# Attention values of all eight batches as fp32 column-tiled products, without 16-bit parts, and a new order ahead of the main loop

## Chip, cores and metric

The kernel runs on one core of one Trainium2 chip. The metric is the device time of one execution in microseconds (us), the median over several runs. The profile is one execution of its own. The engines are named as the profile names them: PE (TensorE), DVE (VectorE), ACT (ScalarE), POOL (GpSimd), SP (SyncE, which only issues DMAs here).

## What is computed

One transformer layer in fp32: cross-attention with 16 heads of width 8 over a context of 64 rows, and then a gated feed-forward whose 8 experts are summed.

```python
# x (8, 256, 128), ctx (8, 64, 64); HEADS = 16, D_K = 8
def layer(x, ctx):
    h = layernorm(x)
    q, k, v = h @ Wq + bq, ctx @ Wk + bk, ctx @ Wv + bv      # split into 16 heads of 8
    attn = softmax(einsum('bhqd,bhkd->bhqk', q, k) / sqrt(8))
    x = x + concat(einsum('bhqk,bhkd->bhqd', attn, v)) @ Wo + bo
    h = layernorm(x)
    return x + sum(silu(h @ Wg[e]) * (h @ Wu[e]) @ Wd[e] for e in range(8))   # FFN = 512
```

## The kernel before

Two batches (512 rows of x) are a chunk, so there are four chunks (`NC = 4`, `CB = 2`). All engines have their instructions written out in order by hand, each in its own function under `nc.Block()`; semaphores (`wait_ge`, `then_inc`) tie them together, and nothing is reordered by a scheduler.

The program has a front and a main loop.

- The main loop runs over `c` (chunk) and `k` (32 steps a chunk: 8 experts times 4 slices of 128 hidden units), plus four half steps at the end. A step is gate, up and down of one slice. Each is a product of fp16 parts: the weights and the rows are split into a high and a low fp16 part, and three 128x512 matmuls (high·high, low·high, high·low: lines L1216, L1217, L1220) make one fp32-like product. So a step has nine matmuls of 512 columns on PE. ACT computes silu or tanh (L649, L651) and the high part `hh` (L658), DVE multiplies (L941, or L944 and L948), POOL makes the low part `hl` (L471). During the first chunk ACT and DVE also convert the expert weights to fp16 parts (`weight_high` L593, `weight_low` L819).
- The attention of the next chunk's two batches is woven into the steps of the current chunk: `pieces(c, k)` gives, for a step, which stage `s` of which batch comes then. Stages 0 to 3 are the scores and row maxima of four head groups `r`, 4 to 8 bring the maxima into the operands (`max_high`, `max_low` L362, `maxima_T` L1066, `shift_rows`), 9 to 12 are the shifted scores (L1072) and their exponentials (`exps` L571), 15 is the product with the values (`values`), 17 the output projection (`project` L1098), 18 to 21 the second layernorm.
- The front does the same for the two batches of the first chunk (there `exps` is L569), takes the keys, queries and values of the other chunks as far as they are needed, and computes power-of-two scales: `weight_gram` (L1111) multiplies the weights with themselves to bound their norms, twelve times eight matmuls, and `weight_norms`, `weight_norms_all` and `factors` turn the result into `wscale` (L904), for which `weight_high` and with it the main loop wait.

The probabilities `prob` come out of ACT in fp32, 128 partitions (two halves of 64 keys) by four head groups by 512. Before the product with the values they are split as well: ACT makes the high part with `high_part` (L577), POOL the low part with `prob_low` (L368). For the first two batches the values are split into three bf16 parts (`value_high`, `value_low` on POOL, L393 to L403), for the other six into two fp16 parts (`scaled_value_parts`, L412 and L414, in steps 1 to 4 of the first chunk). `values(b)` then has 48 + 16 = 64 small matmuls for a batch of the first chunk and 24 + 16 = 40 for every other: each has 32 output columns (one of four column tiles of the array, `ps[32 * r:32 * r + 32, ...]`) and 256 moving columns, and the tile `r` changes with every matmul. The last 16 are against ones and give the sums of the softmax. `norm_out(b)` (DVE, L788 and L791 or L793) divides, `project(b)` follows.

Of the kernel before, what the change touches and what calls it, by code (L numbers as in the profile page):

```python
# [6 lines left out]
F32 = mybir.dt.float32  # L7
# [7 lines left out]
P = 128  # L15
# [8 lines left out]
def build(nc, x, ctx_in, Wq, bq, Wk, bk, Wv, bv, Wo, bo, Wg, Wu, Wd, out):  # L24
# [19 lines left out]
    with ExitStack() as es:  # L44
# [56 lines left out]
        v_part = [sb(f"v_part{n}", [P, CB, PAIRS, 32], BF16) for n in range(3)]  # L101
        v_part16 = [sb(f"v_part16_{n}", [P, B - CB, PAIRS, 32], F16) for n in range(2)]
        wv_s = sb("wv_s", [DC + 1, D])
        v_ones = sb("v_ones", [P, 2, 32], BF16)
# [5 lines left out]
        p_hi = sb("p_hi", [P, R, 2 * LQ], F16)  # L110
        p_lo = sb("p_lo", [P, R, 2 * LQ], F16)
# [25 lines left out]
        def p_part(parts, b, r):  # L137

            if b == 1:
                return (hh, hl)[parts][r][:, :]  # L140
            return (p_hi, p_lo)[parts][:, r, :]
# [4 lines left out]
        v_sb = y_sb[0][:, :].rearrange("p (b r d) -> p b r d", b=B, r=PAIRS)  # L146
        v_res = y_sb[1][:, :].rearrange("p (b r d) -> p b r d", b=B, r=PAIRS)
# [8 lines left out]
        KR_BANK = (4, 7, 0, 6)  # L156
# [5 lines left out]
        XT_BANK = (None, 6, SH_BANK, SH_BANK)  # L162
# [59 lines left out]
        s_v1, s_vr, s_v2, s_v3 = sem("v_part1"), sem("v_residue"), sem("v_part2"), sem("v_part3")  # L222
# [7 lines left out]
        s_st_ps, s_p, s_ph, s_pl = sem("shifted_in_psum"), sem("prob_ready"), sem("prob_hi"), sem("prob_lo")  # L230
# [92 lines left out]
        def _(pool):  # L323
# [62 lines left out]
            def value_block(tile, b0, b1, j, a, c0):  # L386
                return tile[LK * j:LK * j + LK, b0:b1, :, :].rearrange("p b (g a) c -> p (b g) a c", a=2)[:, :, a, c0:c0 + DH]

            def value_high(h, b0, b1, j, a):
                n, c0 = 4 * h + 2 * j + a, 16 * a + DH * j  # L390
                if n > 0:
                    pool.wait_ge(s_v3, n)
                pool.tensor_copy(value_block(v_part[0], b0, b1, j, a, c0), value_block(v_sb, b0, b1, j, a, 0)).then_inc(s_v1, 1)  # L393
                pool.wait_ge(s_v1, n + 1)
                pool.tensor_tensor(value_block(v_res, b0, b1, j, a, 0), value_block(v_sb, b0, b1, j, a, 0),
                                   value_block(v_part[0], b0, b1, j, a, c0), ALU.subtract).then_inc(s_vr, 1)

            def value_low(h, b0, b1, j, a):
                n, c0 = 4 * h + 2 * j + a, 16 * a + DH * j
                pool.wait_ge(s_vr, n + 1)  # L400
                pool.tensor_copy(value_block(v_part[1], b0, b1, j, a, c0), value_block(v_res, b0, b1, j, a, 0)).then_inc(s_v2, 1)
                pool.wait_ge(s_v2, n + 1)
                pool.tensor_tensor(value_block(v_part[2], b0, b1, j, a, c0), value_block(v_res, b0, b1, j, a, 0),  # L403
                                   value_block(v_part[1], b0, b1, j, a, c0), ALU.subtract).then_inc(s_v3, 1)

            def clear(n):
                part = v_part[n] if n < 3 else v_part16[n - 3]
                pool.memset(part[:, :, :, :].rearrange("p b r c -> p (b r c)").bitcast(F32), 0.0).then_inc(s_vz, 1)
# [9 lines left out]
            def attention(b, s):  # L418
                if s == 4:
                    max_low(b)  # L420
                if 9 <= s < 13:
                    prob_low(b, s - 9)
# [930 lines left out]
```

## Time and profile before

| | us |
|---|---|
| median of 3 runs | 346.19 |
| lowest, highest | 345.2, 347.48 |
| the profiled execution, its own time | 346.38 |
| its span, first to last instruction | 344.3 |
| outside the span | 2.08 |
| PE busy | 321.4 |
| ACT busy | 252.0 |
| POOL busy | 237.6 |
| DVE busy | 232.8 |

A busy PE is not a PE at its peak: matmuls are pipelined, and the profile gives each its time from start to end, which overlaps the next. The pace of PE is read from the starts of rows that follow each other. "Idle before" is time in which an engine did nothing ahead of an instruction, with the engine whose signal ended it.

### The profile page before, as it was taken

What the parts mean: (1) busy time and instruction counts of PE and PEld (TensorE: products, weight loads), DVE (VectorE), ACT (ScalarE), POOL (GpSimd) and SP (SyncE); (2) the same over time, 40 slices, a digit from 0 to 9 for tenths busy, and PEclk for the clock granted to TensorE, in tenths of its full rate; (3) what the DMA queues carried; (4) which work ended last, traced back from release to release, by engine and by line L of the source; (5) the groups of instructions that cost most, each with busy time, mean ns of one, the idle gap of its engine ahead of it and who ended that gap; (6) DMA issues with size and microseconds to landing.
All of it is one profiled execution on the core that took longest, in us unless ns stands there. A gap on an engine that the chain in (4) does not pass through costs nothing.

```text
span 344.3 us, 5892 instructions
## 1 busy us (share of the span) xinstructions
PE 321.4 (93%) x1986; PEld 169.0 (49%) x1986; DVE 232.8 (68%) x409; ACT 252.0 (73%) x463; POOL 237.6 (69%) x273
## 2 busy tenths in 40 slices
PE   6897889997989999998999999999999999999995
PEld 5676744443534435453554344444544444444464
DVE  6998889977987755655749778776846434334334
ACT  5676676799989586599876665699985776565674
POOL 6886738979786675669885774568785765655663
PEclk9989999999999999999999999999999999999999
DMA  2995010000001100000001000000000000000000
GB/s 71 314 351 170 17 31 0 2 0 0 4 5 20 34 0 2 31 0 2 2 11 37 12 2 0 30 3 0 3 0 2 0 0 32 0 1 3 0 0 32
DMA packets 14882, 10.54 MB, mean 31 GB/s; under 512 B 3842, under 2 KB 12804, under 8 KB 14852
## 3 DMA queue, kind: packets, MB, share of 16 engines
q1 hardware_dynamic: 14852, 10.17, 9.9%
q8 instruction: 16, 0.26, 0.3%
q14 instruction: 14, 0.11, 0.1%
HBM read 7.74 MB, written 1.05 MB: 26 GB/s over the span
## 4 chain that ended last, share of the span: by engine, by line
PE 46%; DVE 15%; ACT 14%; POOL 12%; issue 9%; SPq 1%; DMA 1%; POOLq 0%; ACTq 0%; DVEq 0%
PE ps L1220 13%; PE ps L1216 13%; PE ps L1217 13%; POOL hl L471 7%; ACT hh L658 4%; POOL p_lo L368 3%; DVE w L819 3%; ACT sg L651 2%; DVE nmax L772 2%; ACT sg L649 2%; DVE r_sum L788 1%; ACT w L593 1%; DVE h L941 1%; ACT q_op L557 1%; DVE gated L944 1%
## 5 line engine op out<-in xcount | busy, mean ns | idle before, releaser
L471 POOL TENSOR_TENSOR hl<-h,hh 128x512 f16<-128x512 f32 (+1 forms) x131 | 148.9, 1139 | 90.2 <-ACT hh L658 89.2
L1216 PE MATMUL ps<-xh,w 128*128 128x512 f16 (+1 forms) x264 | 98.5, 373 | 3.2 <-DVE w L819 2.3
L941 DVE SCALAR_TENSOR_TENSOR h<-ps,fac,sg 128x512 f32<-128x512 f32 (+1 forms) x80 | 57.5, 722 | 62.3 <-ACT sg L649 61.7
L1217 PE MATMUL ps<-xh,w 128*128 128x512 f16 (+1 forms) x264 | 98.4, 373 | 0.0
L1220 PE MATMUL ps<-xl,w 128*128 128x512 f16 (+1 forms) x264 | 98.3, 373 | 0.0
L658 ACT CAST hh<-h 128x512 f16<-128x512 f32 (+1 forms) x132 | 79.0, 598 | 6.1 <-DVE h L941 2.9
L649 ACT ACTIVATE sg<-ps,fac 128x512 f32<-128x512 f32 (+1 forms) x80 | 53.2, 665 | 41.0 <-PE ps L1220 40.8
L944 DVE SCALAR_TENSOR_TENSOR gated<-sg,ps 128x512 f32<-128x512 f32 x52 | 35.5, 683 | 23.3 <-ACT sg L651 23.1
L1220 PE MATMUL ps<-hl,w 128*128 128x512 f16 (+1 forms) x132 | 49.2, 373 | 1.4 <-POOL hl L471 1.4
L1216 PE MATMUL ps<-hh,w 128*128 128x512 f16 (+1 forms) x132 | 49.2, 373 | 0.0
L1217 PE MATMUL ps<-hh,w 128*128 128x512 f16 (+1 forms) x132 | 49.1, 372 | 0.0
L1216 PEld LDWEIGHTS ps<-xh,w 128*128 128x128 f16 x264 | 25.8, 98 | 37.6 <-DVE w L819 5.2
L651 ACT ACTIVATE sg<-ps,fac 128x512 f32<-128x512 f32 x52 | 35.5, 683 | 10.6 <-PE ps L1220 10.1
L1220 PEld LDWEIGHTS ps<-xl,w 128*128 128x128 f16 x264 | 25.8, 98 | 29.4
L948 DVE SCALAR_TENSOR_TENSOR h<-ps,gated 128x512 f32<-128x512 f32 x52 | 36.0, 692 | 5.8 <-DVE gated L944 0.5
L1217 PEld LDWEIGHTS ps<-xh,w 128*128 128x128 f16 x264 | 25.8, 98 | 27.5
L368 POOL TENSOR_TENSOR p_lo<-prob,p_hi 128x512 f16<-128x512 f32 x28 | 33.7, 1209 | 0.0
L819 DVE SCALAR_TENSOR_TENSOR w<-w,wscale 128x512 f16<-128x512 f32 x24 | 26.9, 1122 | 9.7 <-ACT w L593 9.6
L1220 PEld LDWEIGHTS ps<-hl,w 128*128 128x128 f16 x132 | 12.9, 97 | 17.9 <-POOL hl L471 3.4
L772 DVE TENSOR_REDUCE nmax<-ps 128x8 f32<-128x512 f32 (+1 forms) x28 | 21.0, 757 | 0.1
L571 ACT ACTIVATE prob<-ps,steps 128x512 f32<-128x512 f32 x24 | 16.3, 680 | 2.5 <-PE ps L1072 2.5
L577 ACT CAST p_hi<-prob 128x512 f16<-128x512 f32 x28 | 17.3, 618 | 0.9
(189 smaller groups left out, 373.9 us busy)
## 6 DMA issues: line engine op xcount, KB each, us to landing
w<-in_L_ffn_Wg SPq DMA_DIRECT2D x4, 512.0 KB, 8.8
w<-in_L_ffn_Wu SPq DMA_DIRECT2D x4, 512.0 KB, 8.8
w<-in_L_ffn_Wd SPq DMA_DIRECT2D x4, 512.0 KB, 9.7
x_sb<-in_x SPq DMA_DIRECT2D x3, 256.0 KB, 6.6
q_op<-q_hi SPq DMA_DIRECT2D x24, 32.0 KB, 1.9
out_rows<-y_sb SPq DMA_DIRECT2D x3, 256.0 KB, 2.1
q_op<-q_lo SPq DMA_DIRECT2D x12, 32.0 KB, 1.9
k_op<-k_rows SPq DMA_DIRECT2D x24, 8.0 KB
```

What stands on the lines that cost most here:

```text
L368: pool.tensor_tensor(p_part(1, b, r), prob[:, r, :], p_part(0, b, r), ALU.subtract).then_inc(s_pl, 1)
L471: pool.tensor_tensor(hl[i % 4][:, cols], h32[:, i % 4, cols], hh[i % 4][:, cols], ALU.subtract).then_inc(s_hl, 1)
L649: nc.scalar.activation(sg[i % 2][:, cols], ps[:, u % 2, cols], ACT.Silu, scale=fac[:, 7:8]).then_inc(s_sg, 1)
L651: nc.scalar.activation(sg[i % 2][:, :], ps[:, u % 2, :], ACT.Tanh, scale=fac[:, 0:1]).then_inc(s_sg, 1)
L658: nc.scalar.copy(hh[i % 4][:, cols], h32[:, i % 4, cols]).then_inc(s_hh, 1)
L819: nc.vector.scalar_tensor_tensor(out=w16[:, 3 + m, e, :], in0=w32[:, m, e, :], scalar=wscale[:, m:m + 1], in1=w16[:, m, e, :], op0=ALU.mul ...
L941: nc.vector.scalar_tensor_tensor(out=h32[:, i % 4, cols], in0=ps[:, 2 + u % 2, cols], scalar=fac[:, 1:2], in1=sg[i % 2][:, cols], op0=ALU. ...
L944: nc.vector.scalar_tensor_tensor(out=gated[i % 2][:, :], in0=sg[i % 2][:, :], scalar=1.0, in1=ps[:, u % 2, :], op0=ALU.add, op1=ALU.mult). ...
L948: nc.vector.scalar_tensor_tensor(out=h32[:, i % 4, :], in0=ps[:, 2 + u % 2, :], scalar=H_SCALE, in1=gated[i % 2][:, :], op0=ALU.mult, op1= ...
L1216: nc.tensor.matmul(dst, w16[:, m, e, cols], hi, start=start, stop=False)
L1217: nc.tensor.matmul(dst, w16[:, 3 + m, e, cols], hi, start=False, stop=False)
L1220: return nc.tensor.matmul(dst, w16[:, m, e, cols], lo, start=False, stop=stop)
```

## The change

- `prob` stays fp32 as the moving operand. `high_part` on ACT and `prob_low` on POOL are gone (32 instructions each). A second buffer `prob2` takes the odd batches; `exps(b)` waits for `values(b - 2)` (`s_o_ps, b - 1`) and no longer for the low parts.
- The values stay fp32 in `v32`; ACT copies them from PSUM into their places between zeros, and the splitting on POOL is gone (16 instructions in the front, 8 in the first steps), as are the copy `wv_s` of the value weights and two scale steps. The five clears on POOL become one of 128x1536.
- `values(b)` has 16 matmuls for each batch, fp32 by fp32, 32 output columns and 256 moving columns: eight with the values, eight with ones.
- The order in front is new on PE and DVE: `values(0)` stands right behind `maxima_T(1)`, `keys` and `weight_gram` come in other places, `bounds` goes ahead of the row maxima of batch 1, `key_parts(r)` are spread between `norm_out`, `residual` and `norm2`, and `weight_norms` stands behind all of them. On POOL `root2(1)` goes ahead of the key operands. `keys` use other PSUM banks, `rows_T(1)` too.

```diff
+        prob2 = sb("prob2", [P, R, 2 * LQ])
-            def prob_low(b, r):
-                pool.wait_ge(s_ph, n_exp(b, r))
-                if b >= CB:
-                    pool.wait_ge(s_o_ps, b)
-                pool.tensor_tensor(p_part(1, b, r), prob[:, r, :], p_part(0, b, r), ALU.subtract).then_inc(s_pl, 1)
...
             def exps(b, r, bank):
                 act.wait_ge(s_st_ps, n_exp(b, r))
-                if b > 0:
-                    act.wait_ge(s_pl, n_exp(b - 1, r))
+                if b >= CB:
+                    act.wait_ge(s_o_ps, b - 1)
...
-            def high_part(b, r):
-                act.wait_ge(s_p, n_exp(b, r))
-                if b >= CB:
-                    act.wait_ge(s_o_ps, b)
-                nc.scalar.copy(p_part(0, b, r), prob[:, r, :]).then_inc(s_ph, 1)
...
             for r in range(R):
                 first_query_low(1, r)
             bounds_squared()
+            bounds()
             row_max(1, 0, 2, S0_BANK[1][0])
             row_max(1, 2, 4, S0_BANK[1][2])
             max_parts(1)
-            bounds()
             norm_stats(4, 8, s_x[2])
-            for r in range(R):
-                key_parts(r)
             norm_out(0)
+            key_parts(0)
             residual(0)
             norm2(0)
+            key_parts(1)
             scales()
...
             norm_out(1)
-            weight_norms()
+            key_parts(2)
             residual(1)
             norm2(1)
+            key_parts(3)
+            weight_norms()
             query_low(1)
...
             def values(b):
-                pe.wait_ge(s_ph, n_exp(b, R - 1))
-                pe.wait_ge(s_pl, n_exp(b, R - 1))
-                if b < CB:
-                    parts, i = v_part, b
-                    terms = [(part, n, a) for a in range(2) for part in range(2) for n in range(3)]
-                else:
-                    parts, i = v_part16, b - CB
-                    terms = [(part, n, a) for a in range(2) for part, n in ((0, 0), (0, 1), (1, 0))]
-                for k, (part, n, a) in enumerate(terms):
-                    for r in range(R):
-                        nc.tensor.matmul(ps[32 * r:32 * r + 32, O_BANK[b], 0:LQ], parts[n][:, i, 2 * r + a, :], p_part(part, b, r)[:, LQ * a:LQ * a + LQ],
-                                         start=(k == 0), stop=(k == len(terms) - 1))
...
+                pe.wait_ge(s_p, n_exp(b, R - 1))
+                for ones in range(2):
+                    for a in range(2):
+                        for r in range(R):
+                            w = v_ones32[:, 16 * a:16 * a + 32] if ones else v32[:, b, r, 16 * a:16 * a + 32]
+                            mm = nc.tensor.matmul(ps[32 * r:32 * r + 32, O_BANK[b], LQ * ones:LQ * ones + LQ], w, prob_of(b)[:, r, LQ * a:LQ * a + LQ],
+                                                  start=(a == 0), stop=(a == 1))
                 mm.then_inc(s_o_ps, 1)
```

On PE in the front, from the shifted scores of batch 0 and 1 (L1072) to the product with the values of batch 0 (L1086, L1091); L1111 is `weight_gram`, L1025 `keys`. Before:

```order
L1111 MATMUL ps<-w 128x128 x8
L1025 MATMUL ps<-h,yT 96x384 x2
L1072 MATMUL ps<-q_op,k_op 128x256 x4
L1086 MATMUL ps<-p_hi,v_part 32x256 x12
L1086 MATMUL ps<-p_lo,v_part 32x256 x12
L1086 MATMUL ps<-p_hi,v_part 32x256 x12
L1086 MATMUL ps<-p_lo,v_part 32x256 x12
L1091 MATMUL ps<-p_hi,v_ones 32x256 x4
L1091 MATMUL ps<-p_lo,v_ones 32x256 x4
```

The same place of the changed kernel; L998 are the shifted scores, L1027 `weight_gram`, L992 `maxima_T(1)`, L1007 the values, L952 `keys`, L1014 `project(0)`:

```order
L1027 MATMUL ps<-w 128x128 x8
L998 MATMUL ps<-q_op,k_op 128x256 x4
L1027 MATMUL ps<-w 128x128 x8
L992 MATMUL ps<-ident,nmax_parts 128x128 x2
L1007 MATMUL ps<-prob,v 32x256 x8
L1007 MATMUL ps<-prob,v_ones 32x256 x8
L998 MATMUL ps<-q_op,k_op 128x256 x4
L952 MATMUL ps<-h,yT 96x384
L998 MATMUL ps<-q_op,k_op 128x256 x4
L952 MATMUL ps<-h,yT 96x384
L1027 MATMUL ps<-w 128x128 x16
L1007 MATMUL ps<-prob,v 32x256 x8
```

The values of batch 0 moved ahead of all keys and of all shifted scores of batch 1, and 64 matmuls became 16. `project(0)` stands behind the values of batch 1 in both.

On DVE in the front, from `norm_out(0)` (reciprocal and product) on. Before, where L800 is `residual`, L807 and L810 `norm2`, L883 and L886 `weight_norms`:

```order
L750 TENSOR_SCALAR k_rows<-ps,steps 96x6x64
L752 SCALAR_TENSOR_TENSOR k_rows<-ps,steps,k_rows 32x6x64
L788 RECIPROCAL r_sum<-ps 128x256
L791 TENSOR_TENSOR r_sum<-ps,r_sum 128x256
L800 TENSOR_TENSOR x_sb<-ps,x_sb 128x256
L807 BN_STATS stats<-x_sb 128x6 x2
L810 BN_AGGR mv<-stats 128x2 x2
L837 TENSOR_SCALAR steps<-inv_bound 128x1
```

The changed kernel, where L682 and L684 are `key_parts`, L728 `residual`, L735 and L738 `norm2`, L765 the first of `scales`:

```order
L720 RECIPROCAL r_sum<-ps 128x256
L722 TENSOR_TENSOR r_sum<-ps,r_sum 128x256
L682 TENSOR_SCALAR k_rows<-ps,steps 96x6x64
L684 SCALAR_TENSOR_TENSOR k_rows<-ps,steps,k_rows 32x6x64
L728 TENSOR_TENSOR x_sb<-ps,x_sb 128x256
L735 BN_STATS stats<-x_sb 128x6 x2
L738 BN_AGGR mv<-stats 128x2 x2
L682 TENSOR_SCALAR k_rows<-ps,steps 96x6x64
L684 SCALAR_TENSOR_TENSOR k_rows<-ps,steps,k_rows 32x6x64
L765 TENSOR_SCALAR steps<-inv_bound 128x1
```

All four pairs of key parts stood ahead of the reciprocal; now one pair stands behind each of the two `norm_out` and one behind each of the two `norm2`, the last one ahead of `weight_norms`.

## Rows read from the trace of the kernel before

**Rows 1.** The page: span, and busy time with share and instructions of each engine.
```profile
span 344.3 us, 5892 instructions
PE 321.4 (93%) x1986; PEld 169.0 (49%) x1986; DVE 232.8 (68%) x409; ACT 252.0 (73%) x463; POOL 237.6 (69%) x273
```

**Rows 2.** Busy time by stretch of the loop: PE, PEld, DVE, ACT, POOL; clock, DMA.
```profile
45.00:125.00 80.00, 71.53 (x410) 32.95 (x409) 65.87 (x97) 67.85 (x120) 60.80 (x63) 1.00 0.04 9
125.00:257.00 132.00, 128.93 (x772) 63.14 (x771) 90.54 (x149) 101.05 (x180) 93.12 (x96) 1.00 0.03 9
257.00:344.30 87.30, 83.83 (x430) 42.02 (x428) 37.78 (x60) 53.85 (x99) 51.12 (x50) 1.00 0.02 7
```

**Rows 3.** Waits of PE from 43 us on: who for whom, us in total, times, longest.
```profile
PE ps L1066 <- POOL nmax_parts L362: 3.5, 4, 1.4
PE ps L1216 <- DVE w L819: 2.3, 2, 1.4
PE ps L1058 <- DVE nmax L772: 2.0, 6, 0.9
PE ps L1220 <- POOL hl L471: 1.4, 4, 0.6
...
PE ps L1072 <- ACT prob L571: 0.5, 1, 0.5
PE ps L1216 <- DVE gated L944: 0.4, 1, 0.4
```

**Rows 4.** Timeline of PE around the values of one batch: start, length, instructions.
```profile
254.48 0.40 PE L1086 MATMUL ps<-p_hi,v_part 128*32 128x256 f16 x8
...
255.15 0.28 PE L1091 MATMUL ps<-p_hi,v_ones 128*32 128x256 f16 x4
255.26 0.28 PE L1091 MATMUL ps<-p_lo,v_ones 128*32 128x256 f16 x4
...
255.69 0.39 PE L1216 MATMUL ps<-hh,w 128*128 128x512 f16 x1
```

**Rows 5.** Timeline of PE in the front: fp32 products.
```profile
12.81 1.89 PE L1046 MATMUL ps<-xnT,h 128*96 128x256 f32 x8
...
15.64 0.28 PE L1155 MATMUL ps<-sums,ones_all 128*128 128x4 f32 x2
15.86 0.38 PE L1156 MATMUL ps<-ones 1*128 1x1 f32 x2
```

**Rows 6.** The page's costliest groups: the two kinds of split that go.
```profile
L368 POOL TENSOR_TENSOR p_lo<-prob,p_hi 128x512 f16<-128x512 f32 x28 | 33.7, 1209 | 0.0
L577 ACT CAST p_hi<-prob 128x512 f16<-128x512 f32 x28 | 17.3, 618 | 0.9
```

**Rows 7.** Timeline of PE in the front: values of both batches, last grams, queries, value rows.
```profile
27.11 0.51 PE L1086 MATMUL ps<-p_hi,v_part 128*32 128x256 f16 x12 [1.42 <-issue]
...
33.53 0.51 PE L1086 MATMUL ps<-hh,v_part 128*32 128x256 f16 x12
...
35.88 1.54 PE L1111 MATMUL ps<-w 128*128 128x128 bf16 x24
37.26 1.07 PE L1053 MATMUL ps<-xnT,wq_s 128*128 128x512 f32 x2
...
39.16 1.50 PE L1031 MATMUL ps<-wv_s,h 65*128 65x128 f32 x12
```

**Rows 8.** Timeline of DVE in the front.
```profile
17.17 2.36 DVE L772 TENSOR_REDUCE nmax<-ps 128x16 f32<-128x1024 f32 x2
...
28.34 0.61 DVE L750 TENSOR_SCALAR k_rows<-ps,steps 96x384 f16<-96x384 f32 x1
...
29.64 1.76 DVE L788 RECIPROCAL r_sum<-ps 128x256 f32<-128x256 f32 x1
...
37.65 0.55 DVE L883 TENSOR_TENSOR gated<-ps,ident 128x384 f32<-128x384 f32 x1
...
42.34 0.17 DVE L904 TENSOR_SCALAR wscale<-fac 128x3 f32<-128x3 f32 x1
```

More of the change, by code:

```diff
@@ L100, in build @@
         bq_s = sb("bq_s", [P, 1])
[L101 to L104, printed above, removed]
+        v32 = sb("v32", [P, B, R, 48])
+        v_ones32 = sb("v_ones32", [P, 48])
         q_op = sb("q_op", [P, CB, R, LQ], F32R)
@@ L135, in operands, with prob_of, value_blocks @@
             return (q_op, k_op) if b < CB else (q_op16, k_op16)
[L137 to L141, printed above, removed]
+        def prob_of(b):
+            return prob2 if b % 2 == 1 else prob
+        def value_blocks(tile, j):
+            return tile.rearrange("p b r (a c) -> p (b r) a c", c=2 * DH)[LK * j:LK * j + LK, :, 0:3:2, DH * j:DH * j + DH]
         ctxT = h32[0:DC + 1, 0:2, :].rearrange("p a f -> p (a f)").rearrange("p (b m k) -> p b m k", b=B, m=2)
@@ L871, in _ @@
             max_parts(1)
-            bounds()
             norm_stats(4, 8, s_x[2])
-            for r in range(R):
-                key_parts(r)
             norm_out(0)
+            key_parts(0)
             residual(0)
             norm2(0)
+            key_parts(1)
             scales()
@@ L1181, in _ @@
                 shifted(1, r, SH0_BANK[1][r])
-            pe.wait_ge(s_v3, 4)
-            pe.wait_ge(s_kl, 2)
-            values(0)
+            keys(0)
             for r in range(2, R):
@@ L1187, in _ @@
                 shifted(1, r, SH0_BANK[1][r])
-                weight_gram(1, r - 1)
-            weight_gram(2, 0)
+            keys(1)
+            weight_gram(0, 2)
+            weight_gram(1, 0)
+            values(1)
             pe.wait_ge(s_wo, 16)
             project(0)
+            weight_gram(1, 1)
+            pe.wait_ge(s_kl, 1)
+            keys(2)
+            rows_T(1)
+            weight_gram(1, 2)
+            pe.wait_ge(s_kl, 2)
+            keys(3)
+            weight_gram(2, 0)
+            project(1)
+            queries(1)
             for m in range(1, 3):
                 weight_gram(2, m)
-            pe.wait_ge(s_kl, R)
-            values(1)
-            rows_T(1)
-            for m in range(3):
-                weight_gram(3, m)
-            queries(1)
-            project(1)
-            weight_norms_T()
-            rows2_T(0)
-            pe.wait_ge(s_p, 2 * R)
-            pe.wait_ge(s_scaled, 4)
+            pe.wait_ge(s_scaled, 3)
             for b in range(CB, B):
@@ L1207, in _ @@
             mm.then_inc(s_v_ps, 1)
+            for m in range(3):
+                weight_gram(3, m)
+            rows2_T(0)
+            weight_norms_T()
+            warm(8, 0)
             weight_norms_spread()
```

147 lines of the change are left out of this document (39 added, 108 removed).

## Prediction

> **What bounds the kernel now.** I read the page first: the span is 344.3 us and PE is busy for 93% of it, with ACT, POOL and DVE between 68% and 73% [rows 1]. Then the loop by stretch [rows 2]. From 45 us, where the loop starts, to the end PE is idle for 80.0 − 71.5 = 8.5, 132.0 − 128.9 = 3.1 and 87.3 − 83.8 = 3.5 us, together 15 us of 299. So the loop is bound by PE, and what other engines lose or win there can be worth 15 us at most. The granted clock is 1.00 in all three stretches, the 2.4 GHz level. Third, the waits of PE in the loop [rows 3] say whose work those idle times wait for: POOL's low part of the maxima 3.5 us, the converted weights 2.3, the row maxima 2.0, POOL's `hl` 1.4, and small ones by ACT and DVE. Most of it lies in the first chunk, where ACT and DVE also convert weights. Last, the timelines of PE: around the values of one batch [rows 4], of fp32 products [rows 5], and of the front [rows 7, 8].
>
> The change takes work from ACT and POOL, which wait for PE more often than PE for them, and gives PE another kind of product. Its price on PE is the largest term.
>
> **The values on PE, per batch in the loop.** Before: 40 tiled matmuls. Four of them, one on each column tile, take 255.26 − 255.15 = 0.11 us, while one row of four is 0.28 us long: four tiles run side by side, and the next four start when the first are through [rows 4]. Ten such groups are 1.10 us; from the first value matmul to the next step's first matmul the trace has 255.69 − 254.48 = 1.21, so 0.11 is drain.
>
> After: 16 products in fp32. In the front an fp32 product of 256 moving columns over the whole array is two instructions: 4 calls show as x8 in 1.89 us [rows 5]. A row of matmuls ends 0.28 − 0.11 = 0.17 us after its last pace [rows 4], so the eight follow each other every (1.89 − 0.17) / 8 = 0.22 us [rows 4, 5]. So a product is two parts of 0.22 us, four times an fp16 matmul of the same width. The two parts of a product stand next to each other in the queue: two different calls in a row show as x2 and x2, not mixed [rows 5]. That decides how far the four tiles can overlap, which no row of before shows for fp32. There are three possibilities:
>
> - Full overlap: 16 products at 4 parts' worth of 0.11 us, over four tiles: 16 × 0.44 / 4 = 1.76, with the drain 1.87 us. Against 1.21 that is +0.66 a batch, +4.0 for six batches.
> - Overlap at the seams: the parts start in queue order, and the second part of a product sits on the same tile as the first, so it waits 0.22 us. Behind it the first part of the next product (another tile) can start at once, and it runs beside that second part; its own second part then waits 0.22 again. Each product costs 0.22: 16 × 0.22 = 3.5, with the drain 3.6 us, +2.4 a batch, +14.5 for six.
> - No overlap of fp32 tiles: 32 parts of 0.22 = 7.0, with the drain 7.15, +5.9 a batch, +35.6 for six.
>
> I take the middle one. The rows say that fp16 tiles do overlap and that a tile takes its next matmul only when it is through with the last; the pairs on one tile follow from the rows too. What has to be assumed is only that a matmul that waits for its tile holds back those behind it. The order before never tests this, since its tile changes with every instruction.
>
> The Trainium skill bears on this point (TensorE: Matmul & The Clock Gate, Part 3 on packing small matmuls): matmuls keep their program order in start and in end, a strict queue, and only weight loads are pulled ahead. By that rule the seam case holds. Its page TensorEngine Tiling (Array Packing), Theoretical Speedup, gives up to four times for operands of 32 columns, which would be the full overlap. The trace agrees with both for fp16 and with neither for fp32.
>
> **What ACT and POOL lose.** ACT drops 28 casts of 0.62 us and four more like them, POOL 28 subtractions of 1.21 us and four more [rows 6]. In the loop that is 24 × 0.62 = 15 us of ACT and 24 × 1.21 = 29 us of POOL. Only where PE waits for them does it count: of rows 3 I strike the waits for the POOL maxima (3.5), for the weights that come late out of ACT and DVE (2.3), for `hl` (1.4), for `prob` (0.5) and for `gated` (0.4), 8.1 us. POOL reached the maxima late because a 1.2 us low part and an `hl` stood ahead; the weights were late because ACT had 0.62 us more in each of those steps. The row maxima (2.0 us, DVE) are late next and stay, and so do the waits for `norm_out` and for the end. I take −8; the bounds are 0 (if the same waits move to DVE) and −10 (with the 0.16 us of pipeline that each stall also opens). The single scalar less in `norm_out`, the dropped splitting of the values in the first steps and the new wait of `exps` for `values(b − 2)`, which is a whole batch old, are 0: PE or ACT covers them.
>
> **The front.** The steps up to the maxima of batch 1 stay. Those maxima take 2.36 us for two and start at 17.17 [rows 8]; now the four small steps of `bounds` stand ahead of them (I take 0.8 us for the four, 0.2 each like the small step L904 with 0.17 [rows 8]). The first gram waits for the first maximum, now at 17.17 + 0.8 + 1.2 = 19.2, and the shifted scores of batch 0 behind it are some 0.8 us later. With gram, two shifted products of two parts, the last exponentials and `maxima_T(1)`, 2.6 us in all, `values(0)` starts at 21.8 instead of 27.1 [rows 7], since no low parts and no keys stand ahead. It ends at 21.8 + 3.5 = 25.3.
>
> Before, from the start of `values(0)` to that of `values(1)` it was 33.5 − 27.1 = 6.4 us [rows 7], with 1.9 of values, an idle stretch and more grams in it. Now I count 3.5 of values, 0.9 and 0.9 of shifted scores, two keys (1.3), two grams (1.0, from 1.54 / 3 each [rows 7]), no wait: 7.5, so `values(1)` runs from 29.3 to 32.8, and `project(0)` behind it to 33.4. From here DVE is the chain: residual and norm about 1.2, a pair of key parts 2 × 0.61 [rows 8], scales about 0.8, and `norm_out(1)`, 1.76 and about 0.4 for the product behind it [rows 8], end at 38.9. `project(1)` waits for that (0.5), and PE still has queries 0.9 (1.07 less its tail), two grams 1.0, the value rows 1.3 (1.50 less its tail) and three grams 1.4 behind it [rows 7]: 44.0. Before, the last gram was done at 35.88 + 1.54 = 37.4 [rows 7] because `project(1)` and the value rows stood behind it, and from the start of `weight_norms` to that of L904 it was 42.34 − 37.65 = 4.7 us, with 1.2 of residual and norm in it [rows 8]. These are now ahead, so L904 comes at 44.0 + 0.2 + 3.5 = 47.7: +5.3 us for the seam case. With full overlap both value blocks are 3.5 − 1.76 = 1.75 us shorter and the same walk gives +1.7; with none it gives +5.3 + 2 × 3.5 = +12.3. The walk may be off by some 3 us either way, since most of its waits hang on several engines.
>
> **Sum.** 344.3 + 14.5 + 5.3 − 8 = 356.1 us of span. The profiled execution has 346.38 − 344.3 = 2.1 outside it and stands 0.2 from the median of the runs, so I leave that away: 358.2 us, 3.5% over 346.19. A difference under about 1% can't be told from no change for this kernel.
>
> **Rivals.**
> - Full overlap on the four tiles. 344.3 + 4.0 + 1.7 − 8 = 342.0, with 2.1: 344.1, no slower than before. For it: the fp16 rows, where four tiles take 0.11 us together [rows 4], and nothing in them ties this to the type. Against it: the paired parts on one tile [rows 5]. It decides from the point where a group of four products takes under 0.6 us; the break-even of the loop (+2.3 us left of the 8 after the front) is 0.6 to 0.7 us a group.
> - No overlap in fp32. 344.3 + 35.6 + 12.3 − 8 = 384.2, with 2.1: 386.3. For it: no fp32 tile of 32 columns stands in the trace. Against it: tile and moving columns are the same, only the parts differ.
> - PE's price is smaller than the relief: overlap is full, the front gains instead of losing (−2, since POOL's low parts no longer hold up batch 1 and the stall of 1.42 us ahead of the values [rows 7] go) and −10 of stalls vanish: 344.3 + 4.0 − 2 − 10 + 2.1 = 338.4.
>
> **Chances.** Overlap at the seams 0.50, full overlap 0.30, none 0.10, full overlap with a better front 0.05, something between the first two 0.05. The forecast is the likeliest, 358.2; its own range is 353 to 364 (front ±3, relief 0 to 10 weighed towards 8). The range that is to hold 8 in 10 takes in full overlap and leaves out no overlap: 341.5 to 364. Faster by over 1% (under 342.7) is the better front and a third of full overlap: 0.14. Within 1%: the rest of full overlap, 0.22. Slower by over 1%: 0.64.
>
> **What would show it.** In the profile of the changed kernel: the first and the last start of the value matmuls of one batch, 3.5 us apart (1.8 or 7.0 for the rivals), 32 instructions; PE idle in the loop down from 15 to about 7 us; no wait of PE for the POOL maxima over 0.5 us; the first value matmul near 21.8 us; `wscale` near 47.7 us. If four consecutive products start within a few hundredths of a us, the queue isn't held back by a waiting tile and the forecast is wrong by some 14 us. If `wscale` comes before 42 us, the walk through the front is wrong.

## The result and the profile after

The changed kernel takes 342.54 us, the median of 4 runs from 341.05 to 343.5. The kernel before took 346.84 us in the runs beside it (345.2 to 347.76). The ratio is 0.988, with a 95% interval of 0.985 to 0.991: 1.2% faster, where 3.5% slower was forecast. The profiled execution took 342.39 us, 1.9 of them outside its span of 340.5.

The page of the changed kernel, span and busy time, against [rows 1]:

```profile
span 340.5 us, 5522 instructions
PE 323.3 (95%) x1882; PEld 168.7 (50%) x1882; DVE 226.8 (67%) x406; ACT 234.0 (69%) x431; POOL 191.3 (56%) x213
```

PE is busy for only 1.9 us more, ACT for 18 and POOL for 46 us less, and the span is 3.8 us shorter.

Where do the 3.8 us come from? The loop starts with the first product of the gate and ends with the span. The timeline of PE of the changed kernel (start, length, instructions, in brackets the idle time before and who ended it) shows its start:

```profile
48.71 0.38 PE L1135 MATMUL ps<-xh,w 128*128 128x512 f16 x1
```

and that of the kernel before:

```profile
45.20 0.38 PE L1216 MATMUL ps<-xh,w 128*128 128x512 f16 x1
```

So the front became 48.71 − 45.20 = 3.5 us longer, and the loop shorter by (344.3 − 45.2) − (340.5 − 48.7) = 299.1 − 291.8 = 7.3 us. These two numbers, start and length of the loop, are what I read from every kernel below.

The values of one batch, timeline of PE of the changed kernel, against [rows 4]:

```profile
250.22 1.07 PE L1007 MATMUL ps<-prob,v 128*32 128x256 f32 x16
251.10 1.05 PE L1007 MATMUL ps<-prob,v_ones 128*32 128x256 f32 x16
252.08 0.39 PE L1135 MATMUL ps<-hh,w 128*128 128x512 f16 x1
```

The 32 parts take 252.08 − 250.22 = 1.86 us up to the next step's first matmul, where the case of full overlap says 1.87 and the forecast said 3.6. Each group of 16 parts is one row 1.07 us long, four starts 0.22 us apart and a tail: the parts start four at a time, each time four within 0.02 us, one on each tile. So the first part of tile 1 doesn't wait for the second part of tile 0, which stands ahead of it in the queue.

The waits of PE from 43 us on, changed kernel, against [rows 3] (who for whom, us in total, times, longest):

```profile
PE ps L1020 <- DVE xn L841: 1.1, 1, 1.1
PE ps L1139 <- POOL hl L415: 1.0, 3, 0.6
PE ps L984 <- DVE nmax L704: 1.0, 2, 0.9
PE ps L1033 <- DVE wnorm L811: 1.0, 1, 1.0
PE ps L998 <- ACT prob L514: 0.7, 1, 0.7
...
PE ps L1135 <- DVE w L747: 0.5, 1, 0.5
```

Two of the six rows (`xn`, `wnorm`) belong to the front. The 3.5 us for POOL's low part of the maxima are gone, the 2.3 us for converted weights are 0.5. By stretch, where the last is to be read against [rows 2]:

```profile
48.00:80.00 32.00, 30.40 (x156) 14.36 (x154) 27.47 (x44) 27.29 (x48) 20.25 (x19) 1.00 0.01 2
80.00:125.00 45.00, 43.43 (x255) 20.27 (x254) 35.83 (x56) 37.54 (x67) 27.97 (x31) 1.00 0.06 12
125.00:257.00 132.00, 131.49 (x748) 64.56 (x747) 93.28 (x153) 94.11 (x165) 76.36 (x81) 1.00 0.03 9
257.00:340.60 83.60, 80.05 (x412) 40.12 (x409) 33.95 (x55) 51.32 (x94) 48.62 (x48) 0.99 0.02 7
```

PE's idle time from 48 us on, the sum of the stretches less their busy time, is 1.6 + 1.6 + 0.5 + 3.6 = 7.2 us, where the loop of before had 15.

### The profile page after: what moved, and what is told of

It is laid out like the page before. It is cut to its first block, busy times and chain, and to the rows that moved or that the text cites. A ratio compares the mean times of both kernels' runs of the same rounds, so it can differ in the third digit from the quotient of the medians.

```text
span 340.5 us, 5522 instructions
## 1 busy us (share of the span) xinstructions
PE 323.3 (95%) x1882; PEld 168.7 (50%) x1882; DVE 226.8 (67%) x406; ACT 234.0 (69%) x431; POOL 191.3 (56%) x213
## 4 chain that ended last, share of the span: by engine, by line
PE 72%; DVE 10%; ACT 7%; issue 5%; POOL 3%; DMA 0%; SPq 0%; POOLq 0%; ACTq 0%; DVEq 0%
PE ps L1139 20%; PE ps L1135 20%; PE ps L1136 19%; PE ps L1007 4%; ACT hh L591 2%; PE ps L998 2%; POOL hl L415 2%; DVE nmax L704 1%; PE ps L984 1%; PE ps L1027 1%; ACT w L530 1%; PE ps L1014 1%; ACT sg L584 1%; DVE r_sum L720 1%; DVE q_op L693 1%
## 5 line engine op out<-in xcount | busy, mean ns | idle before, releaser
L871 DVE SCALAR_TENSOR_TENSOR gated<-sg,ps 128x512 f32<-128x512 f32 x52 | 35.6, 684 | 20.8 <-ACT sg L584 19.7
L747 DVE SCALAR_TENSOR_TENSOR w<-w,wscale 128x512 f16<-128x512 f32 x24 | 22.8, 954 | 8.5 <-ACT w L530 8.3
L530 ACT ACTIVATE w<-w,wscale 128x512 f16<-128x512 f32 x24 | 17.3, 724 | 0.6 <-DVE wscale L829 0.6
L1135 PEld LDWEIGHTS ps<-hh,w 128*128 128x128 f16 x132 | 12.9, 98 | 9.3 <-issue 0.9
```

What stands on the lines that cost most here:

```text
L747: nc.vector.scalar_tensor_tensor(out=w16[:, 3 + m, e, :], in0=w32[:, m, e, :], scalar=wscale[:, m:m + 1], in1=w16[:, m, e, :], op0=ALU.mul ...
L871: nc.vector.scalar_tensor_tensor(out=gated[i % 2][:, :], in0=sg[i % 2][:, :], scalar=1.0, in1=ps[:, u % 2, :], op0=ALU.add, op1=ALU.mult). ...
L1135: nc.tensor.matmul(dst, w16[:, m, e, cols], hi, start=start, stop=False)
```

## The experiments

"After" is the changed kernel, the base of each experiment unless it says otherwise. All compute the reference's full result; three of them add idle work, which their text names.

**Is it the row of parts on one tile that decides?** Two kernels with the tiles outermost, one of the kernel after and one of the kernel before.

```diff
-                for ones in range(2):
-                    for a in range(2):
-                        for r in range(R):
+                for r in range(R):
+                    for ones in range(2):
+                        for a in range(2):
```

> The changed kernel with the tile r as the outermost loop in values(b): the eight parts of one column tile stand in a row in PE's queue, and the next tile's come after them. Theory now: a matmul that waits for its tile does not hold back the ones of other tiles behind it, so the block of 32 parts keeps its 1.87 us and the time stays at 342.5 us. Rival, the rule of my prediction (a strict queue), saved by something special to the two parts of one fp32 product: then only parts at the seam of two tiles overlap, the block takes about 29 x 0.216 = 6.3 us, +4.4 us a batch, and the time is about 342.5 + 6 x 4.4 + up to 9 in front = 369 to 378 us. A window of limited depth would lie between.

Measured: 362.71 us, ratio to the kernel before 1.045 [1.042, 1.049]; the loop lasts 306.6 us, 14.8 more than after's. Timeline of PE of this kernel, the values of one batch:

```profile
93.02 1.05 PE L1007 MATMUL ps<-prob,v 128*32 128x256 f32 x4 [0.22 <-ACT q_op L500]
93.91 0.38 PE L1007 MATMUL ps<-prob,v_ones 128*32 128x256 f32 x1
93.91 0.40 PE L1007 MATMUL ps<-prob,v 128*32 128x256 f32 x1
...
96.58 1.03 PE L1007 MATMUL ps<-prob,v_ones 128*32 128x256 f32 x4
97.54 0.39 PE L998 MATMUL ps<-q_op,k_op 128*128 128x256 f16 x2
```

The block takes 4.5 us, so neither side of the expectation came true, neither the 1.87 us of free overlap nor the 6.3 us of the strict queue. What came is the limited depth between them, and the starts show how deep. Eight parts of tile 0 stand in the queue ahead of the first of tile 1. The first four (`v`) run alone. At 93.91, when the fifth starts (`v_ones`), tile 1's first `v` starts within 0.01 us of it, though the sixth, seventh and eighth part of tile 0 stand ahead of it in the queue and have not started. The reading that fits is that a tile holds four matmuls, one that runs and three that wait, and those behind go on to other tiles; only when a tile has its four does the next one for it hold back all behind. Then the last four of each tile run beside the first four of the next: 4 + 4 × 4 = 20 paces of 0.216 us are 4.3, with the drain 4.4, and 97.54 − 93.02 = 4.5 us measured. Against after's 1.9 that is 2.6 us a batch, 15.6 for six, and the loop lost 14.8. The two batches in front lose about as much each: the loop starts at 54.25 instead of 48.71.

> The kernel before with the tile r as the outermost loop in values(b): 6 and then 4 fp16 matmuls of one column tile in a row (12 and 4 for the first two batches). If PE lets other tiles pass a waiting one: block 1.21 us as before, 346.8 us. If the queue is strict in fp16 and only fp32 is special: the block takes about (40 - 7) x 0.11 = 3.6 us, +2.4 us a batch, time about 346.8 + 14 + up to 5 in front = 361 to 366 us.

The same edit in the kernel before, so in fp16: 356.25 us, ratio 1.027 [1.023, 1.030], again between the two expectations. The loop takes 301.7 us against 299.1 and starts at 51.65 instead of 45.20, since in front twelve parts of a tile stand in a row. In the loop it is six `v` parts. Timeline of PE of this kernel:

```profile
263.05 0.39 PE L1086 MATMUL ps<-p_hi,v_part 128*32 128x256 f16 x2
...
263.28 0.49 PE L1086 MATMUL ps<-p_hi,v_part 128*32 128x256 f16 x4
...
264.95 0.39 PE L1216 MATMUL ps<-hh,w 128*128 128x512 f16 x1
```

Tile 1's first comes two paces of 0.11 us behind tile 0's first, not four or six: the sixth part can be taken up when the third starts. The same depth of four, so it isn't a matter of fp32. Counted out with that depth the block is 16 paces, 1.75 us, with the drain 1.86; it takes 264.95 − 263.05 = 1.90, and 1.21 before. For six batches that would be 4.1 us, while the loop lost only 2.6; where the rest went is open.

**The depth, tested from the other side.** Four parts of a tile in a row must cost nothing.

```diff
                 for ones in range(2):
-                    for a in range(2):
-                        for r in range(R):
+                    for r in range(R):
+                        for a in range(2):
```

> The changed kernel with the loops of values(b) as ones, tile r, half a: four parts of one tile stand in a row, then the next tile's. From the start times of e1 (tile 0 starts at 0, 0.24, 0.46, 0.67 and 0.89 us, and the first part of tile 1, which stands behind eight parts of tile 0, at 0.89) the theory is now: each tile holds four matmuls, one that runs and three that wait, and only the fifth holds back those behind it. Then four in a row still overlap fully: block 1.87 us, time 342.5 us as the changed kernel. Rival: a window over the whole queue of fewer than a tile's four parts and the next tile's first, or overlap only at seams: block between 2.8 and 4.4 us, 342.5 + 8 x 0.9 or more, over 349 us.

343.4 us, ratio 0.991 [0.988, 0.994]; the loop is 291.9 us, within 0.2 of after's. Timeline of PE of this kernel, the values of one batch:

```profile
251.82 1.09 PE L1007 MATMUL ps<-prob,v 128*32 128x256 f32 x16
...
253.73 0.39 PE L1135 MATMUL ps<-hh,w 128*128 128x512 f16 x1
```

The block takes 1.91 us, and at each of its first four paces four matmuls start within 0.04 us of each other, one on each tile, though twelve parts of the first three tiles stand ahead of the last tile's first. The depth is four or more by this kernel, and at most four by the last two. This kernel also tells a depth per tile from its nearest rival, one window over the whole queue from which a matmul may start if it is among the first four that haven't started. Such a window gives the same starts as the depth per tile in the kernel with eight parts in a row (20 paces), but here it gives 11 paces of 0.216 us, with the drain 2.5 us instead of the 1.91 measured, and deeper windows give the first kernel fewer than its 20 paces. What in the tile does the holding, the matmuls or the weight loads that go with them, the traces don't tell.

**What the relief of ACT and POOL is worth.** After's values, and the old load beside them: in each of the four steps where the exponentials run, a POOL subtraction, an ACT cast of 128 x 512, or both, of data that nothing reads.

```diff
+                if 9 <= s < 13:
+                    if (b, s) != (CB, 9):
+                        pool.wait_ge(s_dp, 4 * (b - CB) + s - 9)
+                    pool.tensor_tensor(d_pool[:, :], w32[:, 2, 0, :], w32[:, 2, 1, :], ALU.subtract).then_inc(s_dp, 1)
...
                     exps(b, s - 9, P_BANK[(s - 9) % 2])
+                    if (b, s) != (CB, 9):
+                        act.wait_ge(s_da, 4 * (b - CB) + s - 9)
+                    nc.scalar.copy(d_act[:, :], w32[:, 2, 0, :]).then_inc(s_da, 1)
```

Both:

> The changed kernel with idle work put back in the loop at stages 9 to 12 of every batch: on ACT an fp32 to fp16 copy of 128x512 behind each exponential, on POOL a subtraction of 128x512 at the place of the old low part, both on constant weights and into scratch that nothing reads. Nothing waits for them but their own engine. Theory: the relief of ACT and POOL is what the loop won (its length is 291.8 us against 299.1 before, in spite of 0.66 us more on PE for each of six batches, so 11 us of relief); then the loop is 8 to 11 us longer, and the time 350 to 353. Rival: the stalls of before came from the waits that are gone (the exponentials on the low parts, the values on both) and not from the load; then less than 3 us come back, 343 to 345.

350.6 us, ratio 1.011 [1.008, 1.013]; loop 298.5 us, 6.7 longer than after's. That is short of the 8 to 11 us expected for the loop; the time lies in the expected range only because the front came out 1.4 us longer too. The waits of PE from 43 us on in this kernel:

```profile
PE ps L1002 <- POOL nmax_parts L361: 2.9, 3, 1.4
PE ps L1145 <- DVE w L757: 2.1, 2, 1.3
PE ps L1149 <- POOL hl L422: 1.3, 4, 0.6
```

They are nearly the rows of before again: 3.5 for the POOL maxima, 2.3 for `w`, 1.4 for `hl` [rows 3].

POOL alone:

> The changed kernel with only POOL's idle subtraction of 1.2 us at stages 9 to 12 of every batch (e4 had it with ACT's copy, and was 8.1 us slower). Theory: the largest stalls that came back in e4 are waits of PE for POOL's low part of the maxima (1.5, 1.4 and 0.4 us) and for weights out of ACT and DVE (1.0 and 1.5 us), so POOL alone brings back 4 to 5 us: 346.5 to 347.5. Rival: POOL has room (56% busy) and ACT is what matters; then under 2 us, below 344.5.

346.66 us, ratio 0.999 [0.996, 1.001]; loop 295.0 us, +3.2, less than the 4 to 5 expected. Here too the longer front brings the time into the expected range. Its waits:

```profile
PE ps L999 <- POOL nmax_parts L361: 2.4, 2, 1.7
...
PE ps L1142 <- DVE w L754: 1.0, 1, 1.0
```

ACT alone:

> The changed kernel with only ACT's idle fp32 to fp16 copy of 128x512 behind each exponential of the loop (24 of them, 0.62 us each). With both idle works (e4) the loop was 6.7 us longer than the changed kernel's 291.8, with POOL's alone (e8) 3.2. Theory: the two add up, so ACT alone brings back about 3.5 us of loop, mainly as waits for converted weights in the first chunk: 345.5 to 347 us. Rival: each alone is absorbed by PE's slack and only both together are seen in the first chunk; then ACT alone is below 2 us, under 344.5.

347.75 us, ratio 1.000 [0.997, 1.003]; loop 296.3 us, +4.5 where 3.5 was expected. Its waits:

```profile
PE ps L1141 <- DVE w L753: 1.6, 2, 1.3
```

So POOL's part is worth 3.2 and ACT's 4.5 us, together 7.7, somewhat more than the 6.7 of both at once. The wait for the maxima hangs on POOL: it is there with POOL's load and missing with ACT's. The times of all three kernels hold a front that is 0.9 to 1.4 us longer than that of after, though its code is the same. By the windows, the granted clock from 16 to 24 us is 0.79 in all three and 1.00 in the profile of after. That is why the loops are compared, and the times only with care. Held at the same mean clock the times say much the same: the fastest runs, with 0.998 to 1.0, took 343.5 us with POOL's load, 344.75 with ACT's and 341.05 without, so 2.5 and 3.7 us.

**Where the front loses.** Timeline of PE in the front of the changed kernel, against [rows 7]:

```profile
19.71 0.63 PE L1027 MATMUL ps<-w 128*128 128x128 bf16 x8 [1.96 <-DVE nmax L704]
...
21.90 1.07 PE L1007 MATMUL ps<-prob,v 128*32 128x256 f32 x16 [0.17 <-ACT prob L512]
...
27.44 1.07 PE L1007 MATMUL ps<-prob,v 128*32 128x256 f32 x16
...
35.62 1.22 PE L1014 MATMUL ps<-wo_sb,r_sum 128*128 128x128 f32 x4 [1.77 <-DVE r_sum L722]
36.63 1.91 PE L979 MATMUL ps<-xnT,wq_s 128*128 128x512 f32 x2
...
40.74 1.54 PE L1027 MATMUL ps<-w 128*128 128x128 bf16 x24
...
43.52 0.27 PE L1033 MATMUL ps<-ident,wnorm 128*3 128x128 f32 x1 [1.01 <-DVE wnorm L811]
```

and that of DVE, against [rows 8]:

```profile
16.91 1.15 DVE L758 TENSOR_SCALAR bound<-bound 128x4 f32<-128x4 f32 x1
...
18.44 2.34 DVE L704 TENSOR_REDUCE nmax<-ps 128x16 f32<-128x1024 f32 x2
...
42.32 0.56 DVE L808 TENSOR_TENSOR gated<-ps,ident 128x384 f32<-128x384 f32 x1 [3.11 <-PE ps L1027]
...
45.85 0.17 DVE L829 TENSOR_SCALAR wscale<-fac 128x3 f32<-128x3 f32 x1
```

Three places stand out. One of the steps of `bounds` takes 1.15 us instead of the 0.17 of the step ahead of it, so the maxima start at 18.44 and PE idles 1.96 us ahead of its first gram. PE idles 1.77 us ahead of `project(1)`, and behind that idle stretch its products are slow: the queries take 1.91 us, 1.07 before [rows 7], and the granted clock from 32 to 40 us is 0.79. And DVE idles 3.11 us for the last grams, which stand behind `project(1)`.

The first place alone, `bounds` behind the maxima and norm statistics of batch 1:

```diff
             bounds_squared()
-            bounds()
             row_max(1, 0, 2, S0_BANK[1][0])
...
             norm_stats(4, 8, s_x[2])
+            bounds()
             norm_out(0)
```

> The changed kernel with bounds() moved back behind the row maxima of batch 1 (behind norm_stats). Theory: PE's idle 1.96 us at 17.7 us, ahead of the first gram, is the price of bounds standing ahead of the maxima (its second step took 1.15 us beside a POOL instruction); with it gone everything up to values(1) is 1.5 us earlier, and since DVE's and PE's chain to the last gram follows from there, the loop starts 1 to 1.5 us earlier: 341.0 to 341.5. Rival: the exponentials of batch 0 or the DMA of the weights take the place of the wait; then the time stays at 342.5.

339.87 us, ratio 0.982 [0.979, 0.984], 2.7 us less than after. Timelines of PE and DVE of this kernel:

```profile
18.01 0.63 PE L1027 MATMUL ps<-w 128*128 128x128 bf16 x8 [0.23 <-DVE nmax L704]
...
20.20 1.07 PE L1007 MATMUL ps<-prob,v 128*32 128x256 f32 x16 [0.17 <-ACT prob L512]
```

```profile
20.69 0.17 DVE L758 TENSOR_SCALAR bound<-bound 128x4 f32<-128x4 f32 x1
```

That step takes 0.17 us now, the values start 1.7 us earlier, and the loop 1.4 (47.27 us, length 291.8 as after). The gain in the median is more than that of the profiled executions (340.9 against 342.39, 1.5 us), and the mean granted clock of the single runs says why. Run by run the two kernels differ by 1.5 us where the clocks are alike (339.57 against 341.05 us at 0.998, and the profiled ones at 0.993), which is the 1 to 1.5 us expected. But two of after's four runs had only 0.988 and 0.989, and took 342.69 and 343.5 us, while none of this kernel's fell under 0.993.

The third place: all grams ahead of `project(1)`, and on DVE `norm_out(1)` and `weight_norms` earlier, so that they find them done:

```diff
             keys(3)
-            weight_gram(2, 0)
+            for m in range(3):
+                weight_gram(2, m)
+            for m in range(3):
+                weight_gram(3, m)
             project(1)
             queries(1)
-            for m in range(1, 3):
-                weight_gram(2, m)
```

> The changed kernel with another order in front alone: on PE the last five grams ahead of project(1), on DVE key_parts(1) ahead of residual(0), norm_out(1) right behind residual(0), key_parts(2) ahead of weight_norms, weight_norms ahead of residual(1). Theory: the front costs 3.5 us (the loop's first matmul at 48.7 us against 45.2 before) because the last gram stands behind project(1), which waits for norm_out(1). Then wscale comes near 40.5 and the loop's first matmul near 43.5 us, and the time falls by about 5 us, to 337.5. Rival: the weights' DMA or the chain project(1), norm2(1), rows2_T(1) sets the loop's start; then it stays at 47 to 49 us and the time at 341 to 343.

340.75 us, ratio 0.983 [0.981, 0.986], 3.2 us short of the 337.5 that I expected. `wscale` is done 2.3 us earlier (43.59 against 45.85), yet the loop starts only 1.2 earlier, at 47.51. Part of that may be the profiled execution itself, the second longest of six (342.29 us), with the granted clock at 0.79 from 16 to 24 us, where after's is 1.00; at a mean clock of 0.993 this kernel took 340.25 us and after's 342.39, a gain of 2.1. The other part lies ahead of the loop: PE now idles 2.65 us ahead of the second `rows2_T`, and what stands behind it runs at half the clock: its twelve transposes take 1.99 us (1.47 in after), the loop's first products are 0.63 us long.

Both places together, with `keys(2)` ahead of the values of batch 1 as well (and, not shown, `weight_norms_T`, `weight_norms_all` and the second and third `key_parts` earlier):

```diff
             weight_gram(1, 0)
+            pe.wait_ge(s_kl, 1)
+            keys(2)
             values(1)
...
             weight_gram(1, 1)
-            pe.wait_ge(s_kl, 1)
-            keys(2)
```

> The changed kernel with a front in which I use what e3 showed: grams ahead of project(1) as in e3, and besides bounds behind norm_stats (the first gram no longer waits for it), keys(2) ahead of values(1), three key_parts in DVE's idle time ahead of residual(0), weight_norms_T ahead of the value rows, weight_norms_all ahead of query_low. Theory: e3's loop started 1.2 us earlier but at half clock after an idle stretch of PE of 2.65 us (five matmuls of 0.43 us from start to start), and wscale came at 43.6 since key_parts(3) and query_low stood ahead of it; with both mended wscale is near 40, the loop starts near 43 us at full clock, time about 337. Rival: the half clock comes again after the two idle stretches that stay ahead of the loop; then the loop starts near 44 and runs 1 us longer, 339 to 340.

339.33 us, ratio 0.979 [0.976, 0.982]. Timeline of PE of this kernel:

```profile
42.53 0.44 PE L1020 MATMUL ps<-ident,xn 128*128 128x128 f32 x2 [3.06 <-DVE xn L844]
42.81 2.52 PE L942 MATMUL ps<-ident 128*128 128x128 f32 x12
45.13 0.63 PE L1134 MATMUL ps<-xh,w 128*128 128x512 f16 x1
45.55 0.63 PE L1135 MATMUL ps<-xh,w 128*128 128x512 f16 x1
```

The loop starts at 45.13, as before the change, but its first products are 0.63 us long and 0.42 apart, twice the 0.216 of the rest: the rival of the expectation came true, 339 to 340 us instead of 337. One of its five runs had a mean clock of 0.997 and took 337.84 us; three had 0.993 or 0.994 and took 339.2 to 339.3. To see whether it is the idle stretch that does it, the same kernel with work in the gap, transposes that nothing reads:

```diff
             weight_norms_spread()
-            warm(8, 0)
+            warm(32, 0)
             rows2_T(1)
```

> e6 with 32 instead of 8 idle transposes on PE behind the spread of the weight norms, so that PE works until close to the second rows2_T. In e6 PE stood idle for 3.06 us there and its granted clock was half for the transposes after it and the first three matmuls of the loop, which cost about 0.8 + 0.6 us. Theory: the clock stays full, the loop starts 0.9 us earlier and has no slow matmul: e6's 339.3 minus 1.0 to 1.5 us, about 338.0. Rival: the clock has nothing to do with that idle stretch, or the transposes come to stand in the way of rows2_T(1): 339 to 340.

337.78 us, ratio 0.975 [0.971, 0.979]. Timeline of PE of this kernel:

```profile
42.53 0.44 PE L1020 MATMUL ps<-ident,xn 128*128 128x128 f32 x2 [0.43 <-DVE xn L844]
42.81 1.47 PE L942 MATMUL ps<-ident 128*128 128x128 f32 x12
44.12 0.38 PE L1134 MATMUL ps<-xh,w 128*128 128x512 f16 x1
```

The second `rows2_T` starts at the same 42.53, so nothing else has moved, and the same twelve transposes take 1.47 us instead of 2.52. Three of the four runs had a mean clock of 1.0 and took 337.74 to 337.8 us, what the shortest run of the kernel before this one took; the fourth had 0.995 and 339.1 us. By these few runs the work in the gap doesn't shorten the kernel in itself, it makes the lower clock there rarer. In both kernels DVE's chain to `wscale` has steps of 0.5 to 1.0 us, beside POOL's four key operands, which run from 38.10 to 42.14 us, 1.0 us each. Timeline of DVE of the last kernel:

```profile
38.69 0.48 DVE L826 TENSOR_SCALAR wexp<-wnorm 128x3 int32<-128x3 int32 x1
39.20 0.97 DVE L828 TENSOR_SCALAR wexp<-wexp 128x3 f32<-128x3 f32 x1
...
40.41 0.75 DVE L832 TENSOR_SCALAR wscale<-fac 128x3 f32<-128x3 f32 x1
```

These three steps end at 39.17, 40.17 and 41.16, each 0.02 to 0.03 us behind the end of one key operand, as if the step had to wait for the POOL instruction to finish. Not every step does: the reciprocal between them takes 0.18 us. So the last kernel lets POOL's key operands wait until that chain is through:

```diff
             pool.wait_ge(s_kl, R)
+            pool.wait_ge(s_fac, 1)
             for b in range(CB, 2 * CB):
...
-            warm(32, 0)
+            warm(26, 0)
```

> e9 with 26 transposes, and POOL's four key operands of the next chunk wait until DVE is through with the weight factors. In e6 three small DVE steps of the factors took 0.48, 0.96 and 0.75 us beside these POOL instructions where they take 0.17 alone. Theory: wscale comes 1.3 to 1.7 us earlier, time about 336.5. Rival: the key operands are then late for the scores of batch 2 (two steps into the loop), the wait moves there, and the time is that of e9 or longer.

337.16 us (6 runs, 337.12 to 337.34), ratio 0.972 [0.969, 0.975]: 2.8% under the kernel before and the best of all. Its timeline of DVE:

```profile
38.67 0.17 DVE L827 TENSOR_SCALAR wexp<-wnorm 128x3 int32<-128x3 int32 x1
38.88 0.17 DVE L829 TENSOR_SCALAR wexp<-wexp 128x3 f32<-128x3 f32 x1
...
39.29 0.17 DVE L833 TENSOR_SCALAR wscale<-fac 128x3 f32<-128x3 f32 x1
```

`wscale` is at 39.29 instead of 40.41 and the loop starts at 42.92 instead of 44.12. Half of that comes back, since a new wait of 0.5 us for `w` follows and the loop is 0.6 us longer. The key operands now stand beside DVE's first weight conversions, and the first of these takes 1.54 us where it took 0.74 in the kernel before this one: the collision has moved, and the 336.5 us expected are missed by 0.7.

## Why the prediction was wrong

**The values on PE.** This is the step that failed: the choice of the middle case, "that a matmul that waits for its tile holds back those behind it". Two parts next to each other on a tile are not enough for it; the tile takes up to three waiting ones. The measured cost is 1.86 − 1.21 = 0.65 us a batch, 3.9 for six, instead of 14.5. The terms below it were right: two parts for an fp32 product, 0.216 us each, 0.11 of drain. No row of before spoke for the assumption or against it, as the prediction itself said, and still the case got 0.50. The Trainium skill (TensorE: Matmul & The Clock Gate, Part 3) lets matmuls start in program order. The two kernels with tiles outermost show tile 1's first part starting ahead of the sixth to eighth of tile 0 in fp32, and ahead of the fourth to sixth in fp16, so across tiles the rule doesn't hold here. The gain of up to four times that the Trainium skill gives (TensorEngine Tiling (Array Packing), Theoretical Speedup) is nearly reached in fp32: 32 parts of 0.216 us would be 6.9 in a row and take 1.86, 3.7 times less. When the prediction says that the trace agrees with neither for fp32, this is because the trace of before has no fp32 matmul of 32 columns at all.

**The relief of ACT and POOL.** Mechanism right, size too small. The loop became 7.3 us shorter with 3.9 more of values in it, so the relief is 11.2 us, where I took 8 and bounded it at 10. Counted in the timelines of PE from the start of the loop, the visible stalls fell from 29 with 12.3 us to 13 with 4.5 us: 7.8 us, near my 8. What I left out of the value and had only in the bound is the 0.16 us of pipeline that each stall opens besides: 16 stalls fewer are another 2.6. Together 10.4 of the 11.2. The waits that I struck went as I said for the POOL maxima (3.5 to nothing) and mostly for `w` (2.3 to 0.5), but less so for `hl` (1.4 to 1.0) and not for `prob` (0.5 to 0.7); that for the row maxima, which I had let stand at 2.0, halved. Load on ACT and POOL alone gives back 6.7 of the 11.2. The other 4.5 may hang on the chain that the splits formed (`prob` to its high part to its low part to the product), on the splitting of the values in the first steps, which the idle work doesn't put back, or on the moved front; no kernel here tells these apart, and it stays open.

**The front.** +3.5 us, between the +1.7 of my walk with full overlap and the +5.3 of the forecast. Overlap is full, so the walk is to be held against +1.7, with 3.5 us taken from its times behind both value blocks. Up to `norm_out(1)` it holds: values of batch 0 at 21.8, measured 21.90; values of batch 1 at 29.3 − 1.75 = 27.6, measured 27.44; `norm_out(1)` done at 38.9 − 3.5 = 35.4, measured 35.6. (The one long step of `bounds` made the maxima 1.3 us late instead of 0.8, which the rest of that stretch made up.) Behind it the walk is 1.8 us short: last gram done at 44.0 − 3.5 = 40.5, measured 40.74 + 1.54 = 42.3. There I took `project(1)` and the queries at 0.5 + 0.9 us, and from 35.62 to 38.34 they took 2.7. That is 1.3 of the 1.8 us, and it is the half clock behind the idle stretch of 1.77 us. That the last grams behind `project(1)` set the time of `wscale` was right; DVE's 3.11 us of waiting for them show it.

**The sum.** By the case that holds and the measured terms, 344.3 + 3.9 + 3.5 − 11.2 = 340.5, the measured span; it has to close, since the relief was taken as what is left of the loop. The rival of full overlap said 342.0, and is 1.5 too long, since the relief was 3.2 us too small in it and the front 1.8 too short. The forecast's error of 15.7 us is 14.5 − 3.9 = 10.6 from the choice of the case, 3.2 from the relief, and 1.8 from the front, which was too long in the sum (5.3 against 3.5) for the values in it. The time lies in the wide range (341.5 to 364) only since that took in full overlap; the forecast's own range, 353 to 364, missed it. Of the signs named in advance, PE's idle time in the loop (7.2 us for about 7), the missing wait for the POOL maxima and the start of the first values (21.90 for 21.8) came true, while the 3.5 us from first to last value start and `wscale` at 47.7 (45.85) did not. One figure of the rival of full overlap doesn't follow from its own terms: a break-even of 0.6 to 0.7 us for a group of four products spends all 8 us of the relief on the loop, and with 2.3 us left it would be 0.37.

## What to carry to other kernels

Order column-tiled matmuls so that no tile gets more than four in a row, counting an fp32 product as two; up to there the order is free, and with eight in a row a block became 2.4 times as long here. When an engine beside the bounding one is relieved, count the stalls that go and not only their idle time: each costs its idle time plus the pipeline that it opens (0.16 us here). In a front with idle stretches, look at the granted clock of what stands behind a stall of PE, and at small DVE steps that run beside POOL, before believing any walk to a few tenths.

## What the hardware did that I had not expected

- A column tile holds four matmuls, one that runs and three that wait, in fp16 and in fp32. In fp32 (a part every 0.216 us) with eight in a row the next tile starts 0.89 us late, and with four in a row not at all; in fp16 (0.109 us) with six in a row it starts 0.23 us late.
- A small DVE step of 128 x 3 or 128 x 4 elements takes 0.17 us, but up to 1.15 us while POOL works on tiles in SBUF. With POOL's key operands moved away, three steps went from 0.48, 0.97 and 0.75 to 0.17 us each. The slow steps end 0.02 to 0.03 us behind the end of a POOL instruction: the one of 1.15 us in the changed kernel at 18.06, POOL's addition to `x_sb` at 18.04. Not only small steps pay: a 128 x 512 weight conversion went from 0.74 to 1.54 us beside the key operands. What the two share, the traces don't name.
- Behind an idle stretch of PE of 3.06 us the granted clock was the lower of its two levels, 1.2 instead of 2.4 GHz, for the next twelve transposes (2.52 us instead of 1.47) and the first products of the loop. With transposes put into the gap it stayed at the upper level throughout the profiled execution, and the median fell by 1.6 us. Idle time of this size is no sure sign: behind the 1.96 us of idle in the changed kernel (up to 19.71 us) the granted clock stayed at 1.00, behind 1.7 to 2.0 us of idle at the same place and in the same code of the kernels with idle load it fell to the lower level, and in the kernel before it is 0.79 from 16 to 24 us with PE busy for 7.9 of the 8 us.
